# An expert feed-forward kernel: token rows loaded plainly and turned by the matrix engine, and the down product one unit later

## The edit

In the order of the expert stage, the down product of block b-1 stands between units 1 and 2 of block b instead of between 0 and 1, and GpSimd issues the load of piece 1 right behind that of piece 0. From block 3 on, SyncE loads a block's 128 rows as they stand into a new buffer `xrow` (three slots). TensorE turns them in eight pieces of 128x128 behind unit 1 of the block before, into the accumulator bank that is free then, and ScalarE copies the result into `xtb`. Three buffers move to make room, and the waits for what lay there before go with them.

```diff
@@ -65,10 +65,10 @@
 
     st = []
     for b in range(NBK):
-        st.append(("gu", b, 0))
+        st += [("gu", b, 0), ("gu", b, 1)]
         if b:
             st.append(("dn", b - 1, 0))
-        st += [("gu", b, u) for u in range(1, 4)]
+        st += [("gu", b, 2), ("gu", b, 3)]
     return st + [("dn", NBK - 1, 0)]
 
 
@@ -387,9 +387,10 @@
         ctxt = at("ctxt", 2 * D, BF16, 196928)
 
         xtb = at("xtb", 3 * DC * BT, BF16, 49472)
-        hidb = at("hidb", 2 * FC * BT, BF16, 55616)
-        silb = at("silb", 2 * 512, F32, 63808)
-        yst = at("yst", 2 * D, F32, 67904)
+        xrow = at("xrow", 3 * D, BF16, 55616)
+        hidb = at("hidb", 2 * FC * BT, BF16, 61760)
+        silb = at("silb", 2 * 512, F32, 69952)
+        yst = at("yst", 2 * D, F32, 74048)
         ringu = at("ringu", 4 * 8 * D, BF16, 82240)
         ringd = at("ringd", 2 * 8 * D, BF16, 0)
 
@@ -421,6 +422,7 @@
         d_o = [sem("d_o%d" % i) for i in range(2)]
         d_ow = [sem("d_ow%d" % i) for i in range(2)]
         d_xb = [sem("d_xb%d" % i) for i in range(3)]
+        d_xr = [sem("d_xr%d" % i) for i in range(3)]
         d_w = [sem("d_w%d" % i) for i in range(NPIECE)]
         d_yw = [sem("d_yw%d" % i) for i in range(2)]
         d_sl = sem("d_sl")
@@ -435,6 +437,7 @@
         t_ca = sem("t_ca")
         t_wa = sem("t_wa")
         t_gu = sem("t_gu")
+        t_xt = sem("t_xt")
         t_dp = sem("t_dp")
         a_ev = sem("a_ev")
         a_rx = sem("a_rx")
@@ -442,6 +445,7 @@
         a_ca = sem("a_ca")
         a_xf = sem("a_xf")
         a_sil = sem("a_sil")
+        a_xt = sem("a_xt")
         a_y = sem("a_y")
         g_nm = sem("g_nm")
         g_va = sem("g_va")
@@ -483,6 +487,11 @@
         v_sr = sem("v_sr")
 
         acc = [psB[:, 0:512], psB[:, 512:1024], psK[:], psV[:]]
+        acc_t = [psB[:, 0:512].bitcast(BF16), psK[:].bitcast(BF16)]
+
+        def block3(b):
+            o = (b % 3) * DC * BT
+            return xtb[:, o:o + DC * BT].rearrange("p (c n) -> p c n", c=DC)
 
         def xslot(n):
             return xst[:, (n % NX) * D:(n % NX + 1) * D]
@@ -586,9 +595,16 @@
                     for b in range(3):
                         E.wait_ge(t_ca, 2 * (b + 1))
                         load_block(b)
+            def load_rows(b):
+                if b < 6:
+                    E.wait_ge(t_ca, 2 * (b + 1))
+                else:
+                    E.wait_ge(t_xt, b - 5)
+                E.dma_start(out=xrow[:, (b % 3) * D:(b % 3 + 1) * D].bitcast(U16),
+                            in_=d_xs[b * BT:(b + 1) * BT, 0:D]).then_inc(d_xr[b % 3], 16)
+
             for b in range(3, NBK):
-                E.wait_ge(t_gu, 4 * (b - 2))
-                load_block(b)
+                load_rows(b)
             for i in range(2):
                 E.wait_ge(d_yw[i], 16 * ((NBK + 1 - i) // 2))
 
@@ -813,10 +829,10 @@
 
                 if b + 1 < NBK:
                     load_ring(b + 1, 0)
+                    load_ring(b + 1, 1)
                 load_ring(b, 4)
                 load_ring(b, 5)
                 if b + 1 < NBK:
-                    load_ring(b + 1, 1)
                     load_ring(b + 1, 2)
                 add_block(b - 1)
                 if b + 1 < NBK:
@@ -1030,8 +1046,10 @@
                 for k in parts:
                     if k == 0:
                         E.wait_ge(d_w[u], 16 * (b + 1))
-                        if u == 0:
-                            E.wait_ge(d_xb[b % 3], 16 * (b // 3 + 1))
+                        if u == 0 and b < 3:
+                            E.wait_ge(d_xb[b % 3], 16)
+                        elif u == 0:
+                            E.wait_ge(a_xt, b - 2)
                         if n >= 2:
                             E.wait_ge(a_sil, n - 1)
                             E.wait_ge(v_hid, n - 1)
@@ -1048,6 +1066,15 @@
                     if k == 15:
                         mm.then_inc(t_gu, 1)
 
+            def turn_rows(b):
+
+                E.wait_ge(d_xr[b % 3], 16 * (b // 3))
+                E.wait_ge(v_y0, b - 2)
+                for c in range(DC):
+                    mm = E.transpose(acc_t[(b - 1) % 2][:, c * 128:(c + 1) * 128],
+                                     xrow[:, (b % 3) * D + c * 128:(b % 3) * D + (c + 1) * 128], idn[:])
+                mm.then_inc(t_xt, 1)
+
             for v in range(TAIL_END - NSTEP):
                 if v < FILL_STEPS:
                     for k in fill_units(v):
@@ -1059,6 +1086,8 @@
                 if kind == "gu":
                     if b:
                         gate_up(b, u, range(16))
+                    if u == 1 and 3 <= b + 1 < NBK:
+                        turn_rows(b + 1)
                 else:
                     E.wait_ge(v_hid, 4 * (b + 1))
                     if b >= 2:
@@ -1146,7 +1175,7 @@
                 E.activation(silb[:, (n % 2) * 512:(n % 2 + 1) * 512],
                              psA[:, (n % 2) * 1024:(n % 2) * 1024 + 512], AF.Silu).then_inc(a_sil, 1)
 
-            E.wait_ge(t_ca, 2 * 9)
+            E.wait_ge(t_ca, 2 * 12)
             for v in range(TAIL_END - NSTEP):
                 for what, t in ACT_TAIL.get(NSTEP + v, ()):
                     if t >= NE:
@@ -1159,11 +1188,15 @@
                 if kind == "gu":
                     if b:
                         silu(b, u)
+                    if u == 1 and 3 <= b + 1 < NBK:
+                        E.wait_ge(t_xt, b - 1)
+                        E.activation(block3(b + 1), acc_t[b % 2].rearrange("p (c n) -> p c n", c=DC),
+                                     AF.Copy).then_inc(a_xt, 1)
                 else:
                     E.wait_ge(t_dp, 2 * (b + 1))
                     E.wait_ge(v_sr, 1)
                     if b == 0:
-                        E.wait_ge(t_ca, 2 * (NE + 1))
+                        E.wait_ge(t_ca, 2 * TQ)
                     if b >= 2:
                         E.wait_ge(d_yw[b % 2], 16 * (b // 2))
                     E.activation(yst[:, (b % 2) * D + 512:(b % 2 + 1) * D], acc[(b % 2) * 2 + 1], AF.Copy,
```

## What the kernel has to compute

```python
xn = _layernorm(x)
x = x + attn(xn) + ffn(xn)                      # x: 2 x 8192 x 1024

def ffn(x):                                     # 8 experts, FF_DIM 2048, TOP_K 2
    router_probs = softmax(x_flat @ gate_w)
    top_k_probs, top_k_idx = top_k(router_probs, 2)
    top_k_probs = top_k_probs / sum(top_k_probs)
    gate_up = einsum('nd,edh->enh', x_flat, gate_up_w)
    hidden = silu(gate_up[..., :F]) * gate_up[..., F:]
    expert_out = einsum('enf,efd->end', hidden, down_w)
    return sum(expert_out of the two chosen experts * top_k_probs)
```

## Where the time went without the edit

| | us |
|---|---|
| median of 3 executions | 3025.01 |
| lowest, highest | 3005.46, 3138.83 |
| the profiled execution | 3041.42 |
| its span on the slowest core, core 0 | 3039.6 |
| TensorE busy in the span | 2907.8 (96%) |
| ScalarE busy in the span | 2117.3 (70%) |
| mean granted clock of TensorE, core 0 | 0.968 |

### Profiler output for the unedited kernel

The page is one execution under the profiler, slowest core; times in us unless marked ns, Lnnn a source line. Parts: engine busy times, 40 slices in busy tenths (PEclk is TensorE's granted clock), DMA queues, the critical chain, the costliest instruction groups (busy, mean ns, idle before and its releaser), DMA issues.

```text
span 3039.6 us, 91213 instructions; the slowest of 8 cores (3005.3 to 3039.6 us)
## 1 busy us (share of the span) xinstructions
PE 2907.8 (96%) x38146; PEld 1809.4 (60%) x38146; DVE 665.2 (22%) x1137; ACT 2117.3 (70%) x2318; POOL 628.4 (21%) x651
## 2 busy tenths in 40 slices
PE   5999999999999999999999999899999999999998
PEld 3555555555555555555555555444687777877876
DVE  5673111111111111111111111155511111111111
ACT  4787899999999999999999999999211111111111
POOL 3671000011001101010000001033533333333332
PEclk8788899999999999999999999999999999999999
DMA  7775436667656666676565563231364577367630
GB/s 234 214 223 187 170 111 137 161 135 160 145 146 148 143 169 134 149 173 122 131 153 125 131 149 110 80 81 68 122 196 114 122 194 204 76 159 201 174 63 9
DMA packets 136393, 434.85 MB, mean 143 GB/s; under 512 B 77056, under 2 KB 77264, under 8 KB 103744
## 3 DMA queue, kind: packets, MB, share of 16 engines
q0 software_dynamic: 67888, 264.64, 37.7%
q1 hardware_dynamic: 68112, 164.38, 17.7%
HBM read 852.55 MB, written 169.66 MB: 336 GB/s over the span
## 4 chain that ended last, share of the span: by engine, by line
PE 83%; ACT 8%; DMA 5%; issue 3%; DVE 1%; POOL 0%; another core or an unknown queue 0%; POOLq 0%; ACTq 0%; DVEq 0%; SPq 0%
PE psB L920 20%; PE psA L902 20%; PE psA L1045 16%; ACT pt L1106 8%; PE psK L839 7%; PE psV L848 6%; PE psB L1078 4%; DMA ringd<-wsc,widx 3%; PE psK L1078 2%; PE psV L1078 2%; DMA ringu<-wsc,widx 2%; PE psK L843 2%; PE psK L848 1%; PE psV L835 1%; PE psK L992 1%
## 5 line engine op out<-in xcount | busy, mean ns | idle before, releaser
L1106 ACT ACTIVATE pt<-psA 128x1024 bf16<-128x1024 f32 x2048 | 1925.4, 1049 | 112.0 <-PE psA L902 98.6
L920 PEld LDWEIGHTS psB<-vx,pt 128*128 128x128 bf16 x16384 | 615.7, 98 | 476.4 <-issue 476.3
L920 PE MATMUL psB<-vx,pt 128*128 128x65 bf16 x16384 | 860.1, 196 | 10.9 <-issue 8.7
L902 PE MATMUL psA<-qt,kt 64*128 64x512 bf16 x4096 | 812.4, 392 | 30.9 <-ACT pt L1106 26.1
L1045 PE MATMUL psA<-xtb,ringu 128*128 128x128 bf16 x9984 | 583.2, 220 | 19.5 <-DMA ringu<-wsc,widx 10.6
L1045 PEld LDWEIGHTS psA<-xtb,ringu 128*128 128x128 bf16 x9984 | 571.3, 98 | 41.6 <-issue 25.4
L902 PEld LDWEIGHTS psA<-qt,kt 64*128 64x128 bf16 x4096 | 203.5, 92 | 472.4 <-issue 385.3
L1146 ACT ACTIVATE silb<-psA 128x512 f32<-128x512 f32 x156 | 93.1, 597 | 484.1 <-PE psA L1045 478.9
L839 PE MATMUL psK<-xnTs,wqkv 128*128 128x512 bf16 x1024 | 369.5, 395 | 1.9 <-issue 1.5
L848 PE MATMUL psV<-wqkv,xnTs 128*128 128x128 bf16 x3584 | 329.5, 221 | 1.4 <-issue 1.3
L738 POOL DMA_INDIRECT ringu<-wsc,widx x156 | 158.3, 1015 | 339.7 <-PE psA L1045 316.6
(11 more groups left out here) (187 smaller groups left out, 1452.0 us busy)
## 6 DMA issues: line engine op xcount, KB each, us to landing
xnTs<-xnT SPq DMA_DIRECT2D x91, 1024.0 KB
wsc<-gate_up POOLq DMA_DIRECT2D x64, 1024.0 KB, 9.9
xst<-x SPq DMA_DIRECT2D x64, 512.0 KB, 7.4
wsc<-down POOLq DMA_DIRECT2D x32, 1024.0 KB, 9.7
xnT<-xnTs SPq DMA_DIRECT2D x16, 1024.0 KB, 8.7
xs<-zero POOLq DMA_DIRECT2D x13, 792.0 KB, 4.4
xre<-x SPq DMA_DIRECT2D x16, 512.0 KB
out<-outst POOLq DMA_DIRECT2D x16, 512.0 KB, 3.1
```

The lines of the kernel that those rows point to most:

```text
L902: mm = E.matmul(psA[:, o:o + 512], kt[p % 2][hh * 64:hh * 64 + 64, kc * 128:(kc + 1) * 128], qt_[p % 2][hh * 64:hh * 64 + 64, qb * 512:(qb ...
L920: mm = E.matmul(psB[:, hh * 512 + j * 65:hh * 512 + j * 65 + 65], pt[:, po:po + 128], vx[p % 2][:, vo:vo + 65], start=(group_start(g) and ...
L1106: E.activation(pt[:, (g % 4) * 1024:(g % 4 + 1) * 1024], psA[:, (g % 2) * 1024:(g % 2 + 1) * 1024], AF.Exp, bias=EXP_BIAS, scale=0.125).th ...
```

## Expected

TensorE was taken to set the expert stage's pace, interrupted by waits for weights at changes of expert. Waits of -24 us plus turns of 16.5 gave -8 us; with some luck of the slowest core, 3015 us, range 2992 to 3035.

## On the chip

Run time went down by 0.6%.

The changed kernel took 3002.69 us, against 3021.74 us for the kernel before in the same comparison (medians of 20 executions each). The ratio is 0.994, with a 95% interval of 0.9911 to 0.997: some 18 us less, between 9 and 27. The profiled execution took 3000.58 us, with a span of 2999.0 us on core 2. Ratios and spans of cores are of fast executions throughout this text, but the one profiled execution of the kernel before was a slow one, with granted clocks of 0.965 to 0.976 where the changed kernel has 0.994 and 0.995, so the sizes of its waits are only a rough measure.

The account below looks back on a forecast made before the run.

Parts of the forecast that it names:

- A block is given as 21.2 us: Expert stage: TensorE sets the pace, with 64-product units of half of 7.31 us and a down product of about 6.9.
- most waits would go: TensorE's waits for weight rings at changes of expert: most expected to go, 24 us.
- the order gives the tightest piece some 6 us of slack: Units 0 and 1 ahead of the down product: two ring-piece loads start without a 6.9 us gap; least-slack piece gains about 6.
- the plain loads relieve the engines by up to their 8.8%: Transposing loads, 8.8% of the DMA engines, become plain loads of 256 KB, relieving the engines that bring the weights.
- The price of the turns: On TensorE, eight turns for each of 36 blocks at 57 ns each: 0.46 us a block, 16.5 us in all.
- ScalarE's copies hold up nothing: Copies of about 1 us fall on ScalarE, idle during the down product, and hold up nothing.
- The stake: Expert stage, changes of expert: 19.5 us of TensorE's ring waits plus 8 us of clock drops, some 27 us.
- 8 us for the clock: After a 4.5 us wait, 128 products take 10.10 us, not 7.31, at a lower clock; three such drops taken.
- The rival: DMA waits stay, set by weight bandwidth; 16.5 us for turns and about 10 for breaks, 3050 us; no separate chance given.

## Looking back

### Why the prediction was right, and where it missed

The forecast was 3015 us, in a range of 2992 to 3035, from 24 us of vanished waits less 16.5 us of turns. The time came out at 3002.69 us, inside the range, and about 18 us below the kernel before where 8 to 10 were forecast. The range also holds the kernel before (3021.74 us), so the number alone says little; what speaks for the forecast is that the waits went. (A block is given as 21.2 us there, where its own terms, four units of 3.66 and 6.9, add up to 21.5; nothing in the sum uses it.)

**The main cause.** At a change of expert, 12 MB of weights must land within about two blocks, and TensorE waited for them. With the change these waits are 5 to 6 us, summed over the eight cores, against 143.6 us in the one profiled execution of the kernel before (at a granted clock of 0.97). The drops of the clock behind them went too: TensorE is busy 98% at the full clock. Both halves of the change are needed. With the new order alone (transposing loads, no turns) the kernel was 0.28% slower than before (waits of 86.6 us); with the plain loads and turns alone (old order) it was 0.26% slower (78.6 us); with both it was 0.5 to 0.6% faster. When the whole change was run with the transposing loads put back as traffic that nobody reads, it took 0.96% more than the kernel before: that these loads run beside the weights is what costs, not that their result comes late. With the new order alone, three more buffers for the tokens, which let each load start three blocks earlier, did not help either (0.6% slower than before).

**That most waits would go** was right. They went nearly all: no core has more than 3.0 us of them.

**That the order gives the tightest piece some 6 us of slack, and that the plain loads relieve the engines by up to their 8.8%,** named both parts but as two separate gains. This step failed. The runs show that neither gives a gain without the other: the order alone puts two pieces of 2 MB back to back, and with transposing loads beside them weight packets were held (301 of them took over 3 us, up to 15.8 us, where 0.61 is usual; none in the changed kernel). In one stretch of 10 us the DMA engines were busy at a share of 1.11 and moved 64 GB/s in place of 288. A share of busy time does not tell what a kind of transfer does to its neighbours. The old order keeps the down product of 6.9 us between the uses of pieces 0 and 1, so that piece 1 comes free later; with plain loads and that order core 7 still waits 24.2 us, with hardly a packet held. That it is this gap is argued from the program; the runs show that the order is what takes these waits away.

**The price of the turns, 16.5 us,** was right as TensorE's time: 0.45 us a block from the trace, 16.2 us for 36. The Trainium skill, page "TensorE: Matmul & The Clock Gate", Part 4, states about 275 ns for a 128x128 turn within a kernel, by which the 288 turns would cost an estimated 79 us. One turn by itself is recorded with 219 ns here, but turns that follow each other overlap, and eight take 0.45 us, so the trace does not bear out the 79 us. As a term of the slowest core's time it was mis-sized: with every turn made twice the ratio was 0.9953, against 0.995, the mean over all cores rose by 8.3 us, not 16, and the slowest core by 2 us. On core 7 part of it replaced idle time of kind "issue" (13.9 us with single turns, 1.6 with double). With 8.3 us for the turns the sum would be -24 + 8.3, about -16 us (an estimate), near the 18 measured; that a second turn costs what the first does is not shown.

**That ScalarE's copies hold up nothing** was right: a copy takes 1.02 us, and TensorE's waits for ScalarE's Silu are 5.3 and 7.7 us over the eight cores in the two profiled executions of the changed kernel, against 6.4 us with the order alone, where there is no copy.

**The stake was read from core 0,** at 19.5 us of waits, and 8 us for the clock. Core 0 was the slowest in the one profiled execution, but not where the time is set. In the comparison in which the changed kernel ran a second time, cores 6 and 7 are the slowest: their median spans were 2998 and 3006 us before, those of the others 2968 to 2977. In the profile of the kernel before they waited 22.3 and 29.3 us for weights, and they came down by 15 us each, to 2983 and 2991. Their mean granted clock rose from 0.992 and 0.990 to 0.994 and 0.995. Core 0 came down by 1 us, and the other five changed by -7 to +7 us; the mean over all cores fell by only 3.8 us (2981.6 to 2977.8). The metric takes the slowest core, and the gain is larger there. So the forecast came near by luck in part: the stake was that of a core that hardly gained, and the price of the turns was set too high. How the gain divides into waits and clock was not measured.

**The rival, that the waits stay and the time ends at 3050,** did not come. Each half of the change alone shows something like it: waits of 79 to 87 us stayed, and both were slower, though by 8 us and not by 25.

### What to carry to other kernels

Where a stream of weights needs the DMA engines for itself in bursts, loads that transpose should not run beside it; TensorE turns 128 rows of 1024 in 0.45 us, if the rows come plainly. Judge a transfer by what the others wait for when it is there and when it is not, since its own share says nothing of that: with the new order, the transposing loads (8.8% of the DMA engines' time) cost about 1.5% of the kernel, and with the old order taking them out, and turning on TensorE in their place, brought nothing. Two changes that loosen the same bottleneck may each look useless alone: before one is dropped, try them together, and read the stake on the cores that end last, over several executions: on the chip of one comparison these were cores 6 and 7 in the kernel before, on that of the other core 3 more often than any other.

### What the runs showed of the hardware

A transposing load of 256 KB is 1056 packets in the trace, a plain one 144. Where transposing load and weight loads are both under way, their packets (256 B and 16 KB) come by turns: in three stretches of 2 us of the kernel before (core 0, from 2362, 2368 and 2370 us) 53 and 53, 48 and 48, 60 and 60 of them start. From the first to the last packet a transposing load took 1.4 to 3.2 us in quiet stretches of core 0, but two of them, issued a block apart, took 28 to 32 us together at the seven changes of expert in the kernel before. With the unread ones beside the whole change it was 31 to 44 us at most changes of expert, the plain loads of these blocks included. A plain load of the changed kernel took at most 9.6 us on any core. Beside a transposing load, up to 15 weight packets at once were held, the longest for 15.8 us. What holds them is not seen; that one engine which lags holds up the rest would fit, and is only argued. The Trainium skill, page "DMA: Bandwidth & Descriptors", section "Rules for kernel authors", says that "A transpose next to ordinary DMAs needs nothing". As a rule on keeping transfers apart nothing here speaks against it; in time the unread ones cost about 1.5% (ratio 1.0096 with them, 0.995 without, across two chips).

TensorE can stop within a run of matmuls that waits for nothing, for up to 9.8 us. All seven such stops of over 7 us fall in kernels whose transposing loads run beside the weights in the new order, and all of them look alike: the load of instructions, usually there every 6 to 14 us, starts 20.8 to 24.0 us behind the one before, takes 1.0 to 1.1 us, and TensorE goes on 2.4 to 2.6 us after its start. In the table (times in us), "order alone" is the kernel before with the new order, "six buffers" the same with six buffers of tokens, and "unread loads" the whole change with transposing loads that nobody reads.

```
                              TensorE stands        loads of instructions   goes on after
order alone, core 2           2535.99 - 2543.42     2518.02, 2540.92        2.50
order alone, core 7           2212.88 - 2220.06     2196.68, 2217.52        2.54
six buffers, core 1           2550.18 - 2558.75     2533.81, 2556.25        2.50
six buffers, core 3           2228.45 - 2236.89     2213.08, 2234.31        2.57
six buffers, core 6           2207.16 - 2216.47     2190.04, 2214.06        2.41
six buffers, core 7           2415.36 - 2425.14     2398.94, 2422.70        2.44
unread loads, core 1          2661.65 - 2671.46     2646.31, 2668.88        2.57
```

That TensorE lacks instructions in these stops fits all seven. That the load of instructions is late because the DMA engines are held is only argued, and was not tried by itself. Short stops put down to "issue" (0.6 us and less, 34 times on core 7 of the whole change) are of another kind: from 2403 us on nearly all come once a block, 22 us apart. They went with the turns made twice; why is open.
